# Selective scan on all eight cores: decay differences as two 96-row products, transposed y in its own bank, a chunk's own products first, gate projected in chunk 2

## The edit

The decay differences become one product for each of the two banks. Their right side, `steps_of`, holds the negated head selector in rows h, 32+h and 64+h, and beside it, in rows 8+h, 40+h and 72+h, the cumulative sums that turned up in `cumT`; these are put there by 8 DMAs for each pair of chunks. The rows of ones that meet them are set in `cs`. The additive mask product is gone; the product of C and B is multiplied by a triangle on VectorE (`triangle`), and the exponential is held at 1 at most in `mix`. The transposed inputs use bank 2 alone, the transposed y bank 3. On TensorE the order within a chunk is now back, next differences, next front, own transposition, projections; ScalarE takes the exponential before the input copy; VectorE finishes a chunk behind the mix of the next. Projections 3 and 4 (of z0) move from chunk 3 to chunk 2, tap (1, 3) from chunk 2 to chunk 1, `measure` from chunk 3 to chunk 2. (The allocation of the tiles `own_X` and so on is also moved behind the call of the scan.)

```diff
...
         env[k] for k in ("nc", "X", "XN", "XT", "MV", "PS", "w", "banks", "dt", "ws", "ecum", "etot", "cumT", "idb", "Y", "YMV", "mlp"))
     with ExitStack() as ctx:
         sb, sem = phase(nc, ctx, "ms")
-        sel = sb("sel", [P, MH * P], BF16)
-        nsel = sb("nsel", [P, MH * P], BF16)
-        mask = sb("mask", [P, 4, P], BF16)
+        steps_of = sb("steps_of", [96, 2, 2, MH * P], BF16)
+        bct = sb("bct", [P, 2, P])
         yT = sb("yT", [P, DI])
         acc = sb("acc", [P, 3, N])
         xc = sb("xc", [P, 2, 2, N])
...
         small, root_ready = sem("small"), sem("root")
         normed, pool_normed, x_turned, x_copied = sem("normed"), sem("pool_normed"), sem("x_turned"), sem("x_copied")
         raw, steps, act_done, cum_sums, cum_turned, cum_copied = (sem(n) for n in ("raw", "steps", "act_done", "cum_sums", "cum_turned", "cum_copied"))
-        cs_cleared, cum_cleared, logged = sem("cs_cleared"), sem("cum_cleared"), sem("logged")
+        cs_cleared, ones_set, logged = sem("cs_cleared"), sem("ones_set"), sem("logged")
         weights_ready, rest_copied = sem("weights"), sem("rest_copied")
+        spread, diagonal = sem("spread"), [sem(f"diagonal{i}") for i in range(2)]
+        triangled = sem("triangled")
         slanded = sem("slanded")
         prep = sem("prep")
         p1_full = sem("p1_full")
...
         ITEMS = [("bc", 0, 48), ("xs", 0, P), ("xs", 1, P), ("z0", 0, P), ("z0", 1, P), ("x0", 0, P), ("x0", 1, P)]
-        PROJECTED = [(0, 1), (2,), (), (3, 4)]
+        PROJECTED = [(0, 1), (2,), (3, 4), ()]
         FIRST_ROWS = 2
-        TAPPED = [((0, 1), (0, 2), (0, 3)), ((1, 1), (1, 2)), ((1, 3),), ()]
+        TAPPED = [((0, 1), (0, 2), (0, 3)), ((1, 1), (1, 2), (1, 3)), (), ()]
         def normalise(eng, t):
             return eng.tensor_scalar(XN[:, t, :], X[:, t, :], MV[:, t, 0:1], rstd[:, t:t + 1], ALU.subtract, ALU.mult)
...
             sp.wait_ge(x_turned, G)
             sp.dma_start(sel32[:, :], env["s_in"]).then_inc(slanded, 16)
+            sp.wait_ge(prep, 1)
+            slots = steps_of[:, :, :, :].rearrange("p u c k -> p (u c) k")
+            sp.dma_start(slots[:, 1:4, :], slots[:, 0:1, :].to_broadcast([96, 3, MH * P])).then_inc(spread, 16)
+            sp.wait_ge(spread, 16)
+            for q in range(NT // 2):
+                if q < 4:
+                    sp.wait_ge(cum_copied, 1)
+                else:
+                    sp.wait_ge(rest_copied, q // 4)
+                if q >= 2:
+                    sp.wait_ge(diff, 2 * q - 2)
+                for h in range(MH):
+                    sp.dma_start(steps_of[MH + h:96:32, q % 2, :, h * P:(h + 1) * P],
+                                 cumT[h:96:32, 2 * q * P:(2 * q + 2) * P].rearrange("p (c t) -> p c t", c=2)).then_inc(diagonal[q % 2], 16)
         @block.tensor
         def _(pe):
...
             def turn_sums():
                 pe.wait_ge(steps, 14)
-                pe.wait_ge(cs_cleared, 1)
+                pe.wait_ge(ones_set, 3)
                 for q in range(4):
                     for c in range(8):
                         mm = pe.transpose(banks[2 + q].bitcast(BF16)[0:96, c * P:(c + 1) * P], cs[:, q * 8 + c, :], idb[:, :])
                     mm.then_inc(cum_turned, 1)
             def sums_copied():
-                pe.wait_ge(prep, 3)
                 pe.wait_ge(cum_copied, 1)
-                pe.wait_ge(cum_cleared, 1)
             RATES = [turned_rows, cumulative_sums, turn_sums, sums_copied]
...
             def chunk_front(b, u, c):
                 ci = b * 4 + c
-                p = c % 2
                 cols = slice(c * P, (c + 1) * P)
                 if c == 0:
                     pe.wait_ge(conv_ready, b * 4 + 4)
...
                     pe.wait_ge(rest_copied, 3)
-                pe.wait_ge(mixed, ci + 1)
-                T = banks[2 + p]
+                pe.wait_ge(triangled, ci)
+                T = banks[2]
                 for m in range(2):
                     pe.transpose(T[:, m * P:(m + 1) * P], xc[:, u, m, cols], w("ident"))
                 pe.transpose(T[:, DI:DI + 16], BT[:, u, cols], w("ident", 16)[:, 0:16])
...
             def chunk_differences(ci):
+                q2 = ci // 2
+                if ci % 2 == 0:
+                    pe.wait_ge(diagonal[q2 % 2], 16 * MH * (q2 // 2 + 1))
                 pe.wait_ge(decay, ci + 1)
-                cum = cumT[:, bass.ds(ci * P, P)]
+                cum = cumT[0:96, bass.ds(ci * P, P)]
                 for q in range(2):
-                    pe.matmul(banks[q], cum, nsel[:, q * 512:(q + 1) * 512], start=True, stop=False)
-                    pe.matmul(banks[q], idb[:, :], mask[:, :, :].rearrange("p a b -> p (a b)"), start=False, stop=False)
-                    for h in range(4):
-                        k = 4 * q + h
-                        mm = pe.matmul(banks[q][:, h * P:(h + 1) * P], sel[:, k * P:(k + 1) * P], cum, start=False, stop=(h == 3))
+                    mm = pe.matmul(banks[q], cum, steps_of[:, q2 % 2, ci % 2, q * 512:(q + 1) * 512], start=True, stop=True)
                 mm.then_inc(diff, 1)
             def chunk_back(b, u, c):
...
                 pe.matmul(banks[5][0:16, 0:DI], xt[:, p, DI:DI + 16], xw[:, p, :], start=True, stop=True).then_inc(s_sums, 1)
-                pe.wait_ge(y_used, ci + 2)
+                pe.wait_ge(skipped, ci * 2)
                 pe.wait_ge(mixed, ci + 3)
                 for h in range(MH):
                     j, q = h % 4, h // 4
...
             def chunk_turn(ci):
                 pe.wait_ge(skipped, (ci + 1) * 2)
+                pe.wait_ge(y_used, ci + 2)
                 for m in range(2):
-                    mm = pe.transpose(banks[4][:, DI + m * P:DI + (m + 1) * P], yT[:, m * P:(m + 1) * P], w("ident"))
+                    mm = pe.transpose(banks[3][:, m * P:(m + 1) * P], yT[:, m * P:(m + 1) * P], w("ident"))
                 mm.then_inc(y_sums, 1)
             def one(b, u, scan, proj):
...
                 for c in range(TPG):
                     if not scan:
                         RATES[c]()
+                    if scan:
+                        chunk_back(b, u, c)
+                    if scan and c < TPG - 1 or proj and c == TPG - 1:
+                        chunk_differences(b * 4 + c + 1)
                     if scan and c < TPG - 1:
                         chunk_front(b, u, c + 1)
-                    if scan and c < TPG - 1 or proj and c == TPG - 1:
-                        chunk_differences(b * 4 + c + 1)
                     if scan:
-                        if b or c:
-                            chunk_turn(b * 4 + c - 1)
-                        chunk_back(b, u, c)
+                        chunk_turn(b * 4 + c)
                     if proj and (scan or c):
                         for k in PROJECTED[c]:
                             project(b + 1, v, k)
...
                     project(b + 1, v, 6)
             batches(pe, one)
-            chunk_turn(G * TPG - 1)
         @block.scalar
         def _(act):
...
                 act.wait_ge(steps, 10)
                 act.activation(ry, rt, ACT.Exp).then_inc(act_done, 1)
-                act.wait_ge(prep, 3)
+                act.wait_ge(prep, 1)
             def copy_sums():
...
                 if ci >= 2:
                     act.wait_ge(intra, ci - 1)
-                act.activation(xt[:, p, :], banks[2 + p][:, 0:DI + 16], ACT.Copy).then_inc(xt_ready, 1)
+                act.activation(xt[:, p, :], banks[2][:, 0:DI + 16], ACT.Copy).then_inc(xt_ready, 1)
             def chunk_decay(ci):
...
                     if not scan and c in RATES:
                         RATES[c]()
                     ci = b * 4 + c + 1
+                    if scan and c < TPG - 1 or proj and c == TPG - 1:
+                        chunk_decay(ci)
                     if scan and c < TPG - 1:
                         chunk_inputs(ci)
-                    if scan and c < TPG - 1 or proj and c == TPG - 1:
-                        chunk_decay(ci)
                     if proj and c < 2 and (scan or c):
                         for k in PROJECTED[c]:
                             first_tap(n, v, k)
...
                 pool.wait_ge(small, 5)
                 for g in range(G):
                     normalise(pool, g * TPG + TPG - 1).then_inc(pool_normed, 1)
-                pool.wait_ge(pool_normed, G)
-                pool.memset(cumT[96:P, :], 0.0).then_inc(cum_cleared, 1)
-                pool.wait_ge(cum_cleared, 1)
             def one(b, u, scan, proj):
                 if not scan:
...
                     if t % TPG < TPG - 1:
                         normalise(dve, t).then_inc(normed, 1)
                 dve.tensor_copy(idb[:, :], w("ident"))
-                dve.tensor_copy(mask[:, :, :], w("negT").unsqueeze(1).to_broadcast([P, 4, P])).then_inc(prep, 1)
                 dve.memset(cs, 0.0).then_inc(cs_cleared, 1)
+                dve.wait_ge(cs_cleared, 1)
+                for part in range(3):
```

(29 more changed lines are left out.)

## The computation

```python
z0, x0, xBC = zxbcdt[..., :256], zxbcdt[..., 256:512], zxbcdt[..., 768:1056]
dt = softplus(zxbcdt[..., -8:] + dt_bias)
xBC = silu(causal_conv4(xBC) + conv_b)
def step(h, inp):
    x_t, B_t, C_t, dt_t = inp
    dA = jnp.exp(dt_t * A)[:, :, None, None]
    h = dA * h + dt_t[:, :, None, None] * x_t[..., None] * B_t[:, None, None, :]
    y_t = jnp.einsum('bhpn,bn->bhp', h, C_t) + D_param[None, :, None] * x_t
    return (h, y_t)
...
mlp_skip = silu(z0) * x0
return concatenate([mlp_skip, gate * y], axis=-1) @ W_out.T
```

## Baseline

| | |
|---|---|
| median of 3 runs | 848.54 us (848.04 to 849.26) |
| profiled execution | 848.72 us, span of its slowest core 846.9 us |
| spans of the 8 cores | 842.2 to 846.9 us |
| busy over the span | PE 646.0 us (76%), DVE 522.0 us (62%), ACT 354.5 us (42%), POOL 199.2 us (24%) |
| granted TensorE clock, mean by core | 0.849 to 0.862 |

### Its profile

One profiled execution on the slowest core, in us unless ns is written; L12 is line 12 of the kernel. 1 busy time (PEld: TensorE's weight loads), 2 busy tenths in 40 slices (PEclk: granted clock), 3 DMA queues, 4 the chain that ended last, 5 costly groups with the idle time before them and its releaser, 6 DMA issues. The chain is left out here.

```text
span 846.9 us, 10780 instructions; the slowest of 8 cores (842.2 to 846.9 us)
## 1 busy us (share of the span) xinstructions
PE 646.0 (76%) x3625; PEld 387.0 (46%) x3625; DVE 522.0 (62%) x1426; ACT 354.5 (42%) x580; POOL 199.2 (24%) x262
## 2 busy tenths in 40 slices
PE   0999678999999996997996948795685506644985
PEld 0785464454455454775883531222352304421543
DVE  5567954778777775543785758652568477255612
ACT  1453436666666653333453310475223422220561
POOL 1200403444443342444741200000013104000000
PEclk9999759999999997998997975798696556658996
DMA  9000000000000000001100001000000000001000
GB/s 282 32 1 0 0 26 1 2 1 2 1 2 1 2 2 0 2 1 46 54 1 0 1 14 52 11 2 0 1 1 0 0 0 1 0 30 46 3 1 13
DMA packets 6527, 13.45 MB, mean 16 GB/s; under 512 B 1768, under 2 KB 5064, under 8 KB 6088
## 3 DMA queue, kind: packets, MB, share of 16 engines
q1 hardware_dynamic: 6040, 9.77, 3.7%
q10 hardware_dynamic: 432, 2.99, 1.1%
HBM read 9.25 MB, written 0.26 MB: 11 GB/s over the span
## 5 line engine op out<-in xcount | busy, mean ns | idle before, releaser
L1531 ACT ACTIVATE a_Pb<-PS 128x1024 f32<-128x1024 f32 (+3 forms) x64 | 53.7, 865 | 86.0 <-PE PS L1441 43.2
L1586 DVE TENSOR_REDUCE a_mx<-PS 128x1 f32<-128x512 f32 (+3 forms) x128 | 67.2, 581 | 34.9 <-PE PS L1424 21.3
L1422 PE MATMUL PS<-Ks,Qs 128*128 128x512 bf16 (+3 forms) x128 | 47.9, 418 | 18.8 <-issue 14.6
L1847 PE MATMUL PS<-XT,W 128*128 128x512 f32 (+1 forms) x112 | 61.9, 665 | 0.0
L476 ACT ACTIVATE r_gates<-PS,W 128x256 f32<-128x256 f32 x96 | 41.0, 473 | 46.2 <-PE PS L433 44.1
L2180 DVE TENSOR_TENSOR XN<-XN,PS 128x1024 f32<-128x1024 f32 x32 | 38.7, 1211 | 20.3 <-ACT ms_xt L1992 17.7
L427 PE MATMUL PS<-XT,W 128*128 128x256 f32 x192 | 49.3, 395 | 1.2 <-DMA own_slot<-own 1.2
L1439 PE MATMUL PS<-Qs,Ks 128*128 128x512 bf16 (+3 forms) x128 | 36.6, 361 | 16.3 <-issue 14.5
L433 PE MATMUL PS<-r_c,W 128*128 128x256 f32 x192 | 47.8, 386 | 0.0
L1999 ACT ACTIVATE XN<-PS 128x1024 f32<-128x1024 f32 x32 | 32.9, 1029 | 23.6 <-PE PS L1879 23.5
L427 PEld LDWEIGHTS PS<-XT,W 128*128 128x128 f32 x192 | 37.9, 199 | 7.3 <-DMA own_slot<-own 1.6
(11 more groups left out here) (395 smaller groups left out, 1581.2 us busy)
## 6 DMA issues: line engine op xcount, KB each, us to landing
W<-w ACTq DMA_DIRECT2D x1, 1900.0 KB, 16.3
W<-w SPq DMA_DIRECT2D x1, 1900.0 KB, 20.0
WE<-e SPq DMA_DIRECT2D x1, 1536.0 KB, 10.6
Qs<-a_qparts SPq DMA_DIRECT2D x48, 32.0 KB
Ks<-a_kparts SPq DMA_DIRECT2D x48, 32.0 KB
X<-x SPq DMA_DIRECT2D x2, 512.0 KB, 7.6
X<-x ACTq DMA_DIRECT2D x2, 512.0 KB, 7.8
r_w_raw<-q SPq DMA_DIRECT2D x1, 560.0 KB, 7.5
```

Of the source, the lines that this page charges most:

```text
L1422: mm = pe.matmul(bank[:, 0:cols], Qs[:, h, qt * P:(qt + 1) * P], Ks[:, h, 0:cols], start=True, stop=not causal)
L1531: act.activation(Pb[:, kt % 2, 2 * pair:2 * pair + 2, q0:N], PS[:, 2 * pair:2 * pair + 2, q0:N], ACT.Exp).then_inc(exped, 1)
L1586: take(s, kind, n, lambda bank: dve.tensor_reduce(mx[:, s % 2, qt * JH + j:qt * JH + j + 1], bank[:, 0:cols], AX_X, ALU.max))
L1847: pe.matmul(banks[6 + (7 * v + k) % 2][0:rows, :], env["W"][:, a:a + rows], XT[:, bass.ds(b * N, N)], start=True, stop=True).then_inc(p1_f ...
```

## Forecast, written ahead of the run

TensorE was taken as the scan's limit (24.00 of 25 us busy). An added dependence costing 9 to 22 us over seven sequences, plus about 3 us of first DMAs, summed to about +17 us: 865 us, range 845 to 882.

## On the chip

Change in run time: +12.2%.

The changed kernel takes 952.78 us, the median of 4 runs, against 848.9 us before on the same chip: 1.1223 times as long, with a 95% interval of 1.1197 to 1.1248. The forecast was 865 us, 845 to 882. The direction was right, the size was not.

What follows compares the result with a forecast made beforehand.

Steps and rivals of the forecast that it cites:

- 9 to 22 us in the scan: Between sequences and inside them: added dependence and delays cost 1.3 to 3.1 us more a sequence, times seven.
- What TensorE is freed of: 26 us at most: Differences on TensorE: two products instead of twelve free 3.3 us a sequence, 26 us if nothing else stood behind TensorE.
- The exponential starts 1.25 us behind the mix: Turn to the next sequence: products 0.7 and differences 0.45 precede the exponential, starting it 1.7 us later than before.
- VectorE's 5.2 us a chunk "as before": Inside a sequence: VectorE's own order (mix, finish, three taps, advance, skip, mix) costs about 5.2 us a chunk, unchanged.
- 9.0: Turn of a sequence, mix end to mix end: 7.0 us before plus 1.7 later exponential and 0.3 triangle.
- at most 1.9 us for one delay: Last chunk: transposition and projections waiting for the skip, and z0 projections ahead of chunk 3's products, delay it up to 1.9 us.
- 1.3 to 3.1 us: Each sequence: the later turn and the last chunk's delay together add this much.
- the 0.3 us of the triangle: Turn to the next sequence: the triangle adds 0.3 us to the time from mix to mix.
- may be granted a lower clock: TensorE: if it idles more, its granted clock may fall; no separate size given.
- The z0 projections: Ahead of chunk 3's products: 1.8 us that formerly filled TensorE's Silu wait, part of delaying the last chunk up to 1.9 us.
- The start: 3 us: Start of the scan: the first selector and row DMAs add about 3 us once.

## Looking back

### Why the size of the prediction was wrong

The forecast was +17 us: 9 to 22 us in the scan, 3 us at its start, and nothing for the clock. Measured: +104 us.

**The main cause.** The new order of the instructions, above all TensorE's: a chunk's own products first and the next chunk's differences behind them, then its own transposition. With this order alone, on the kernel before, the time was 915.8 us, 66 us more; with the new arithmetic alone, in the old order, it was 856.5 us, 7 us more. Putting only the back part behind the next differences again took the changed kernel from 952.8 to 897.5 us. The order makes one loop out of work that ran side by side: a chunk's back part (the products with its inputs), the next differences, their exponential, the input copy, GpSimd's two products, the next back part. It is passed for every chunk. On it lie the lowered clock (some 43 us) and the lengthened GpSimd product (20 us).

**What TensorE is freed of: 26 us at most.** This was right as a size (at full clock the next matmul starts 0.44 us after the first of the two, where it started 1.27 us after the first of twelve). But none of it came through, even with the new arithmetic in the old order: there VectorE was 20.48 of 25 us busy instead of 19.22, and the back part's wait for VectorE's finish rose from 8.1 to 19.7 us in 135 us.

**"The exponential starts 1.25 us behind the mix", and inside a sequence VectorE's 5.2 us a chunk "as before".** This is the step that failed. I took the mix (VectorE's product of the exponential with that of C and B) for what releases a chunk's back part, counted 0.7 us of products behind it, and took VectorE for the limit inside a sequence. The back part begins only when both of GpSimd's products of the copied inputs are there, and the change puts that input copy behind the exponential on ScalarE. Before, these products were done long ahead: TensorE's weight loads waited 0.2 us for the second of them over the whole run; after, those of the carried part waited 52.4 us. At the turn of a sequence the exponential started 2.83 us behind the mix even in a short turn: 0.53 us until GpSimd is done, 1.60 us for the whole back part, 0.70 us for the differences. Together with a slower front and the triangle, mix to mix took 11.4 us there, and 14.4 us in four of seven turns, not 9.0. Inside a sequence, where I had counted at most 1.9 us for one delay, mix to mix went from 5.0 to 5.9 us to 7.2 to 8.1 us. One pass of the loop took 7.49 us, and 5.91 us at full clock. In all a sequence took 12.5 us more, where I had 1.3 to 3.1 us. That range does not come out of its own terms either: 2.0 us at the turn and up to 1.9 us of delay are 2.0 to 3.9 us, and the turn and three chunks of 5.2 us are 24.6 us, 0.9 us above the 23.67 us of before; no such reading comes near 12.5.

**A cost I did not count at all: two operands from SBUF.** The mix read the product of C and B from PSUM before and reads it from SBUF after. I counted only the 0.3 us of the triangle and took the mix as it was. GpSimd's product beside it went from 0.61 to 1.60 us in every one of 32 chunks. With the masked product kept in PSUM it was 0.615 us again and the kernel took 933.1 us, 20 us less. The Trainium skill, "SBUF — State Buffer", section "Who interferes with whom", states that a VectorE instruction with two SBUF inputs contends with a GpSimd instruction that reads SBUF, that this contention is an exclusive lock, and that the order of issue decides who blocks. The trace agrees: the mix runs from 230.83 to 232.17 us, GpSimd's product starts at 231.04 and ends at 232.64, 0.47 us behind the mix, so most of its 1.60 us passes while the mix goes on.

**The clock, named and not sized.** I wrote that TensorE "may be granted a lower clock" and gave it no time of its own. The granted clock was 0.50 to 0.84 in the windows of the scan, between its two levels of 1.2 and 2.4 GHz, against 1.00 before. With TensorE's waits filled with idle matmuls the clock stood at 1.00 from 165 to 340 us and the kernel took 909.7 us, 43 us less, although it did more. Since those matmuls themselves hold some back parts up (by 0.6 us in chunk 3), 43 us is rather too little than too much for what the clock cost; this bound is argued, not measured by a run of its own. The term matters because the loop contains TensorE twice: the back part took 2.62 us instead of 1.60, the differences with their start-up 1.13 instead of 0.70. The Trainium skill, "TensorE: Matmul & The Clock Gate", section "What's actually happening", tells of the clock as throttled by default and released by activity. The run with filled waits agrees as to the activity: 1.00 in place of 0.50 to 0.84.

**The z0 projections.** I gave them up to 1.9 us a sequence, 13 us in all, as a delay of the last chunk. Moved back to chunk 3 alone they gave 13 to 15 us (939.3 us). That the figures meet is in part luck. The delay was real in four of seven turns, where the projections took 3.62 us at the lower clock and chunk 3's back part began 1.2 us later for it; in the other three they were done before it. Of the gain on the slowest core 1.4 us lie in each sequence and 3.3 us ahead of the first Y copy. And moved back they also fill TensorE's wait for the Silu functions, which went from 3.85 to 1.46 us; how much is which stays open.

**The start: 3 us.** On the slowest core it was about twice that. The first Y copy came 6.0 us later after the change (4.6 us on the mean of the cores), 6.9 us later with the arithmetic alone. The row DMAs for a pair of chunks are eight, each holding its queue for 0.70 us, and the first differences stood at 137.77 us where they stood at 130.13, 7.19 us behind the first row DMA.

The parts do not add up by themselves, since they share waits: order 66, arithmetic 7, together 104. Some 30 us appear only when both are there. The blocked GpSimd product, 20 us in the changed kernel, may be the larger part of them: with the arithmetic in the old order it was blocked in some chunks too, and the kernel was only 7 us slower in all. The rest stays open. How much ScalarE's order alone is worth was not tried.

### What to carry to other kernels

Before a step is moved behind another one on the busiest engine, walk the whole loop that this closes, with every semaphore that the moved step waits for, and not only the one that was last before: a producer with slack of several microseconds (here GpSimd) becomes the limit as soon as its input is issued late. When an engine with a clock of its own starts to wait, price its work in the loop at the lower clock as well. And moving an operand of VectorE from PSUM to SBUF can be a change to GpSimd: here its product beside the mix went from 0.61 to 1.60 us.

### What the runs showed of the hardware

- VectorE's 128x1024 float32 product took 1.221 us with one operand in PSUM, 1.340 us with both in SBUF beside a running GpSimd product (1.23 us with both in SBUF and GpSimd idle, in the run with the arithmetic alone, so the place alone costs next to nothing); the GpSimd product (128x256) took 0.615 us and 1.596 us. It also goes the other way round: in the run with the arithmetic alone a mix that started while GpSimd was in its product took 1.51 us, where others of the same run took 1.23 us.

```profile
210.19 0.62 POOL L2065 TENSOR_TENSOR ms_xdt<-ms_xt,mb_dt 128x256 f32<-128x256 f32 x1
...
210.38 1.51 DVE L2197 SCALAR_TENSOR_TENSOR XN<-XN,ms_bct 128x1024 f32<-128x1024 f32 x1
210.77 1.59 POOL L2071 TENSOR_TENSOR ms_Hd<-ms_H,mb_etot 16x256 f32<-16x256 f32 x1
```

  Those are lines of its timeline: GpSimd's next product, 0.60 us when undisturbed, then took 1.59 us in its turn.
- Idle matmuls of 96x512 bf16, 26 for each sequence, raised the granted clock of the scan (0.50 to 0.84 by window) to 1.00 and shortened the program by 4.5% (909.73 against 952.78 us).
- A DMA of 1.5 KB in six short rows held the SyncE queue for 0.70 us. Eight of them for two chunks were hidden in the scan and showed only at its start.
